# Top-k attention: the exponent moved into the transposed evacuations, a scale step on GpSimd, another order on ScalarE

## The chip, the cores and the metric

The kernel runs on one core of one Trainium2 chip. The metric is device time in microseconds (us): the median of three runs before the change is 5124.61 us (5120.05 to 5127.47).

## The reference

Two layers on an image of 2 x 256 channels x 48 x 48 (N = 2304 positions per image, B = 2). The first, which the change touches, is an attention block that keeps only the 64 largest scores of each row, followed by a projection and an MLP with batch norms; the second is full attention.

```python
q, k, v = heads(conv(x, Wq, bq)), heads(conv(x, Wk, bk)), heads(conv(x, Wv, bv))   # 8 heads of 32
scores = einsum('bhnd,bhmd->bhnm', q, k) * 32 ** -0.5
kth = top_k(scores, 64)[0][..., -1:]
masked = where(scores >= kth, scores, finfo.min)
o = einsum('bhnm,bhmd->bhnd', softmax(masked), v)
```

All arithmetic is float32.

## The kernel before, in words

In the first attention (`attention_top`, lines 273 to 756) a tile is 128 query rows against all 2304 keys. There are 18 tiles in a head of one image and 288 in all, worked on two at a time: a pair, 144 pairs, numbered u = 0 and u = 1 inside. Five engines run fixed instruction lists, written out by hand and held together by semaphores alone; each loops over heads, with the 18 pairs of a head written out inside.

What happens to one pair, in order of data:

1. TensorE: scores of a tile into PSUM (`score`, L366). ScalarE copies them to SBUF, into one of four slots of `scores_all` (`keep_scores`, L449).
2. VectorE: the 8 largest of each of 64 chunks of 36 scores (`chunk_tops`, 64 MAX8 per tile, L560), then `prepare` (L568 to L571). ScalarE makes a first guess from these (`guess_place`, L480 and L483), which VectorE turns into the 64th largest value in `select` (L585 to L616). `select` of one pair runs after the 8th chunk of the next pair's first tile, and `hand_on` after the 20th: it reads a doubt flag that TensorE counted (`count_doubts`, L393 and L395) and ScalarE copied (`keep_any`, L470), searches again if a row is doubtful (L637 and around it), and gives the k-th value on (`give_kth`, L691 and L692, which raises `kth_ready`).
3. ScalarE: a penalty that is zero for kept scores and huge for the others (`penalty`, L465), into `probs[u]`. GpSimd subtracts it from the scores, in place in `probs[u]` (L542).
4. ScalarE: the exponential of the tile with scale and minus the maximum as bias, summed along the row as it goes (`exponentials`, L453).
5. TensorE transposes the tile in five groups of at most four 128x128 blocks (`turn`, L376) through two PSUM banks; ScalarE copies each group to SBUF (`keep_turned`, L460); TensorE multiplies by V (`weigh`, L385) into four row quadrants; ScalarE copies these (L525), TensorE adds them up (`add_quadrants`, L404), ScalarE puts them into `o_top` (`finish`, L489). The division by the row sums comes in `project_out`.

ScalarE's round for pair p thus holds: both exponentials, two score copies of later tiles, ten evacuations, two penalties of pair p+1 and the small steps. A tile's `probs[u]` is free for the next penalty once its five groups are turned, and a slot of `scores_all` is free for a copy once the tile in it has been subtracted.

Of the kernel before, what the change touches and what calls it, by code (L numbers as in the profile page):

```python
# [19 lines left out]
F32 = mybir.dt.float32  # L20
# [6 lines left out]
P = 128  # L27
# [51 lines left out]
def constants(nc, ctx):  # L79
# [5 lines left out]
        "add_up": sb("add_up", [P, D]),  # L85
    }
    made = ctx.enter_context(nc.semaphore("constants_made"))
    Tally.semaphore = ctx.enter_context(nc.semaphore("waits_alone"))
    with nc.Block() as block:

        @block.gpsimd
        def _(pool):
            pool.memset(k["ident"][:, :], 0.0).then_inc(made, 1)
            pool.wait_ge(made, 1)
            pool.affine_select(out=k["ident"][:, :], in_=k["ident"][:, :], compare_op=ALU.not_equal,
                               fill=1.0, base=0, pattern=[[-1, P]],
                               channel_multiplier=1).then_inc(made, 1)

        @block.vector
        def _(dve):  # L100
            dve.memset(k["ones"][:, :], 1.0)
            dve.wait_ge(made, 2)

            for quadrant in range(4):
                rows = slice(D * quadrant, D * quadrant + D)
                dve.tensor_copy(k["add_up"][rows, :], k["ident"][rows, rows])
# [166 lines left out]
def attention_top(nc, cst, operands, q_parts, k_parts, v_all, o_all, sums, load_ahead):  # L273
# [5 lines left out]
    with ctx:  # L279
# [4 lines left out]
        v_s = [sb(f"v{n}", [P, MCH, D]) for n in range(2)]  # L284
# [25 lines left out]
        O_COL, FLAG_COL = PAIR, PAIR + 2 * D  # L310
# [8 lines left out]
        penalty_ready, masked_ready, probs_ready = sem("penalty_ready"), sem("masked_ready"), sem("probs_ready")  # L319
# [30 lines left out]
        def _(pe):  # L350
# [39 lines left out]
            def count_doubts(pair):  # L390

                pe.wait_ge(doubt_ready, pair + 1)
                pe.matmul(ps_o[0:1, FLAG_COL:FLAG_COL + 2], cst["ones"][:, 0:1], doubt[:, :], start=True, stop=True)  # L393
                for u in range(2):
                    last = pe.matmul(ps_o[0:1, FLAG_COL + 2:FLAG_COL + 3], cst["ones"][:, 0:1], doubt[:, u:u + 1],  # L395
# [3 lines left out]
            def add_quadrants(pair):  # L399
# [3 lines left out]
                for u in range(2):  # L403
                    last = pe.matmul(ps_o[:, O_COL + D * u:O_COL + D * u + D], parts[:, P * u:P * u + P],  # L404
# [4 lines left out]
            for s in range(1, 5):  # L409
                score(s, 0, s)  # L410
            count_doubts(0)
            with pe.Fori(0, HEADS) as h:
                for p in range(HEAD_PAIRS):
                    pair, tile = h * HEAD_PAIRS + p, h * HEAD_TILES + 2 * p
                    s = 2 * p
                    pe.wait_ge(probs_ready, tile + 1)
                    turn(s, 0, tile)
                    turn(s, 1, tile)
                    score(s + 5, h, tile + 5)
# [4 lines left out]
                    turn(s, 2, tile)  # L424
                    turn(s, 3, tile)
                    weigh(s, 1, tile)
                    turn(s, 4, tile)
                    weigh(s, 2, tile)
# [9 lines left out]
                    weigh(s + 1, 1, tile + 1)  # L438
                    turn(s + 1, 4, tile + 1)
                    for g in range(2, NTG):  # L440
                        weigh(s + 1, g, tile + 1)
                    add_quadrants(pair)
                    score(s + 6, h, tile + 6)

        @block.scalar
        def _(act):
# [4 lines left out]
            def exponentials(s, h, tile, parity):  # L451
                act.wait_ge(masked_ready, tile + 1)
                act.activation(probs[s % 2][:, :], probs[s % 2][:, :], ACT.Exp, scale=SCALE,  # L453
                               bias=minus_max[parity][:, s % 2:s % 2 + 1], accum_out=sums[:, s, cols(h, 1)]
                               ).then_inc(probs_ready, 1)

            def keep_turned(s, g, tile):
# [4 lines left out]
                               ACT.Copy).then_inc(turned_kept, 1)  # L462
# [5 lines left out]
            def keep_any(pair):  # L468
                act.wait_ge(doubt_counted, pair + 1)
                act.activation(any_doubt[:, :].bitcast(F32), ps_o[0:1, FLAG_COL:FLAG_COL + 3],  # L470
# [15 lines left out]
            def finish(s, h, pair):  # L486

                act.wait_ge(added, pair + 1)
                act.activation(o_all[:, s:s + 2, cols(h * D, D)],  # L489
                               ps_o[:, O_COL:O_COL + 2 * D].rearrange("p (u d) -> p u d", d=D),  # L490
                               ACT.Copy).then_inc(o_kept, 1)

            for s in range(4):
                keep_scores(s, s)
            for u in range(2):
                guess_place(u, 0, 0)
            keep_any(0)
            act.wait_ge(kth_ready, 1)
            for u in range(2):
                penalty(u, 0)  # L500
            guess_place(0, 1, 1)
            with act.Fori(0, HEADS) as h:
                for p in range(HEAD_PAIRS):
                    pair, tile, s, parity = h * HEAD_PAIRS + p, h * HEAD_TILES + 2 * p, 2 * p, p % 2
                    exponentials(s, h, tile, parity)
                    keep_scores(s + 4, tile + 4)
                    guess_place(1, pair + 1, 1 - parity)
                    keep_turned(s, 0, tile)
                    keep_turned(s, 1, tile)
                    exponentials(s + 1, h, tile + 1, parity)  # L510
                    keep_turned(s, 2, tile)
                    keep_turned(s, 3, tile)
                    keep_turned(s, 4, tile)
                    keep_scores(s + 5, tile + 5)
                    keep_any(pair + 1)
                    keep_turned(s + 1, 0, tile + 1)
# [998 lines left out]
```

## Time and profile before

| | |
|---|---|
| profiled execution | 5125.56 us, span 5123.8 us |
| median of three runs | 5124.61 us |
| PE busy | 4131.7 us (81%) |
| DVE busy | 4325.4 us (84%) |
| ACT busy | 4155.0 us (81%) |
| POOL busy | 1502.6 us (29%) |
| granted TensorE clock, mean | 0.832 |

The shares are over the whole program. The top-k attention takes the part of the span from about 110 to about 3250 us; in the page's 40 slices DVE is at 9 tenths or more in all but the first of those, and falls off behind them, so what bounds this stage has to be read inside it. PE is matmul, PEld weight load, DVE VectorE, ACT ScalarE, POOL GpSimd.

### The profile page before, as it was taken

Reading aid. Unit: us, or ns where it says so; the run is one execution under the profiler, and the core shown is the slowest. Engines: PE = TensorE matmul, PEld = TensorE weight load, DVE = VectorE, ACT = ScalarE, POOL = GpSimd, SP = SyncE. Lnnn points to the kernel's source line nnn. Section 1 sums busy time; section 2 is a strip of 40 time slices with the busy share of each in tenths; the row PEclk is TensorE's granted clock in tenths of the full one; section 3 lists DMA queues with packets and bytes.
Section 4 is the critical chain, followed back from the end, with each engine's and each line's share of the span. In section 5 each row is a group of like instructions: output and inputs, shape, how many; then the busy total and the mean of one; then the engine's idle time right before and its main releaser. Section 6 shows DMA issues by size and latency. Waiting matters only on the chain. (4 is left out here: it accounts for less than half of the span.)

```text
span 5123.8 us, 106951 instructions
## 1 busy us (share of the span) xinstructions
PE 4131.7 (81%) x32161; PEld 2787.5 (54%) x32161; DVE 4325.4 (84%) x25276; ACT 4155.0 (81%) x6082; POOL 1502.6 (29%) x362
## 2 busy tenths in 40 slices
PE   8577677776777677767777767899899999999999
PEld 4354444444444444544454444443567777777776
DVE  4999999999999999999999999430368888888886
ACT  2799799998999789989999899644268888888885
POOL 0344445544454444444444444200100000000000
PEclk9677777777777777777777777899799999999999
DMA  6000000000000000000000000200330111111112
GB/s 214 7 18 17 8 17 17 8 17 15 11 17 17 7 17 8 18 16 8 18 18 8 17 17 8 67 6 0 133 93 25 34 25 34 25 34 32 27 34 94
DMA packets 79597, 154.62 MB, mean 30 GB/s; under 512 B 8120, under 2 KB 49464, under 8 KB 73528
## 3 DMA queue, kind: packets, MB, share of 16 engines
q1 hardware_dynamic: 78904, 146.72, 10.1%
q8 instruction: 272, 4.46, 0.4%
q14 instruction: 421, 3.45, 0.2%
HBM read 99.50 MB, written 47.19 MB: 29 GB/s over the span
## 5 line engine op out<-in xcount | busy, mean ns | idle before, releaser
L542 POOL TENSOR_TENSOR a_probs<-a_scores,a_probs 128x2304 f32<-128x2304 f32 x288 | 1460.7, 5093 | 1671.3 <-ACT a_probs L465 1671.3
L560 DVE MAX8 a_top<-a_scores 128x8 f32<-128x36 f32 x18432 | 1831.6, 180 | 57.4 <-ACT a_scores L449 45.9
L376 PE MATMUL a_ps_t<-ident,a_probs 128*128 128x128 f32 x5184 | 965.2, 323 | 594.4 <-ACT a_probs_t L460 458.0
L376 PEld LDWEIGHTS a_ps_t<-ident,a_probs 128*128 128x128 f32 x5184 | 665.8, 162 | 884.4 <-ACT a_probs_t L460 597.8
L465 ACT ACTIVATE a_probs<-a_scores,a_steep_kth 128x2304 f32<-128x2304 f32 x290 | 641.2, 2211 | 183.5 <-DVE a_minus_max L692 183.5
L1292 DVE TENSOR_SCALAR_CACHE_REDUCE b_soft<-b_ps_s 128x2304 f32<-128x2304 f32 x288 | 735.0, 2552 | 26.5 <-PE b_ps_s L1151 8.5
L460 ACT ACTIVATE a_probs_t<-a_ps_t 128x512 f32<-128x512 f32 (+1 forms) x1440 | 725.8, 545 | 18.4 <-PE a_ps_t L376 6.2
L1167 PE MATMUL b_ps_t<-ident,b_soft 128*128 128x128 f32 x5184 | 727.0, 276 | 1.6 <-DVE b_soft_t L1298 0.6
L1167 PEld LDWEIGHTS b_ps_t<-ident,b_soft 128*128 128x128 f32 x5184 | 578.5, 140 | 170.3 <-ACT b_soft_t L1256 60.1
L453 ACT ACTIVATE a_probs<-a_probs,a_minus_max 128x2304 f32<-128x2304 f32 x288 | 637.9, 2215 | 30.5 <-issue 18.5
L366 PE MATMUL a_ps_s<-a_k_stack,a_q_ring 128*128 128x512 f32 (+1 forms) x1465 | 647.3, 601 | 15.9 <-ACT a_scores L449 11.1
L1249 ACT ACTIVATE b_soft<-b_soft,b_minus_max 128x2304 f32<-128x2304 f32 x288 | 637.9, 2215 | 8.2 <-DVE b_soft L1292 8.2
L449 ACT ACTIVATE a_scores<-a_ps_s 128x2304 f32<-128x2304 f32 x292 | 607.0, 2079 | 13.3 <-PE a_ps_s L366 13.3
L385 PE MATMUL a_ps_o<-a_probs_t,a_v 128*32 128x128 f32 x10368 | 575.7, 301 | 0.9 <-ACT a_probs_t L460 0.5
L1256 ACT ACTIVATE b_soft_t<-b_ps_t 128x512 f32<-128x512 f32 (+1 forms) x864 | 421.5, 523 | 166.3 <-PE b_ps_t L1167 166.1
L366 PEld LDWEIGHTS a_ps_s<-a_k_stack,a_q_ring 128*128 128x128 f32 x1465 | 431.9, 318 | 157.1 <-ACT a_scores L449 65.2
L1298 DVE COPY b_soft_t<-b_ps_t 128x512 f32<-128x512 f32 x576 | 394.0, 688 | 82.0 <-PE b_ps_t L1167 80.9
L1151 PE MATMUL b_ps_s<-b_k_stack,b_q_ring 128*128 128x512 f32 (+1 forms) x1440 | 444.1, 406 | 9.7 <-DVE b_soft L1292 5.0
L385 PEld LDWEIGHTS a_ps_o<-a_probs_t,a_v 128*32 128x32 f32 x10368 | 257.8, 114 | 229.3 <-issue 116.3
L1128 POOL COPY b_v<-v_all 128x576 f32<-128x576 f32 x16 | 10.6, 667 | 1260.5 <-PE b_ps_o L1186 1155.3
L1186 PE MATMUL b_ps_o<-b_soft_t,b_v 128*32 128x256 f32 x5184 | 368.4, 384 | 0.6 <-issue 0.6
L404 PE MATMUL a_ps_o<-add_up,a_parts 128*128 128x32 f32 x576 | 147.9, 396 | 264.3 <-ACT a_parts L525 264.3
(133 smaller groups left out, 4138.6 us busy)
## 6 DMA issues: line engine op xcount, KB each, us to landing
a_k_stack<-k_parts SPq DMA_DIRECT2D x72, 288.0 KB, 6.0
b_k_stack<-k_parts SPq DMA_DIRECT2D x72, 288.0 KB, 6.0
a_q_ring<-q_parts SPq DMA_DIRECT2D x294, 64.0 KB
b_q_ring<-q_parts SPq DMA_DIRECT2D x294, 64.0 KB
k_parts<-p_high SPq DMA_DIRECT2D x36, 256.0 KB, 2.1
k_parts<-p_rest SPq DMA_DIRECT2D x36, 256.0 KB, 2.1
q_parts<-p_high SPq DMA_DIRECT2D x36, 256.0 KB, 2.0
q_parts<-p_rest SPq DMA_DIRECT2D x36, 256.0 KB, 2.0
```

Of the source, the lines that this page charges most:

```text
L366: last = pe.matmul(ps_s[:, c:c + n], q_ring[pair % AHEAD_Q][:, P * (s % 2):P * (s % 2) + P], k_stack[b][:, c:c + n], start=True, stop=True)
L376: last = pe.transpose(ps_t[(NTG * s + g) % 2][:, P * m:P * m + P], probs[s % 2][:, P * (m0 + m):P * (m0 + m) + P], cst["ident"][:, :])
L385: last = pe.matmul(ps_o[rows, P * (s % 2):P * (s % 2) + P], v_s[s // MCH][:, m, :], probs_t[:, m, :], start=m < 4, stop=m + 4 >= MCH)
L449: act.activation(scores_all[:, s % 4, :], ps_s[:, 0:N], ACT.Copy).then_inc(scores_kept, 1)
L453: act.activation(probs[s % 2][:, :], probs[s % 2][:, :], ACT.Exp, scale=SCALE, bias=minus_max[parity][:, s % 2:s % 2 + 1], accum_out=sums[ ...
L460: act.activation(probs_t[:, m0:m0 + n, :], ps_t[(NTG * s + g) % 2][:, 0:n * P].rearrange("p (m q) -> p m q", q=P), ACT.Copy).then_inc(turn ...
L465: act.activation(probs[u][:, :], scores_all[:, 2 * parity + u, :], ACT.Relu, scale=-STEEP, bias=steep_kth[parity][:, u:u + 1]).then_inc(pe ...
L542: pool.tensor_tensor(probs[u][:, :], scores_all[:, 2 * (p % 2) + u, :], probs[u][:, :], ALU.subtract).then_inc(masked_ready, 1)
L560: last = dve.max(top8[s // 2 % 2][:, s % 2, c, :], scores_all[:, s % 4, CHUNK * c:CHUNK * c + CHUNK])
L1167: last = pe.transpose(ps_t[(NTG * s + g) % 2][:, P * m:P * m + P], soft[s % 3][:, P * (m0 + m):P * (m0 + m) + P], cst["ident"][:, :])
L1249: act.activation(soft[s % 3][:, :], soft[s % 3][:, :], ACT.Exp, scale=-1.0, bias=minus_max[s % 3][:, 0:1], accum_out=sums[:, s, cols(h + a ...
L1292: dve.tensor_scalar(soft[s % 3][:, :], ps_s[:, 0:N], -SCALE, None, ALU.mult, ALU.min, accum_out=minus_max[s % 3][:, 0:1]).then_inc(shifted ...
```

## The change

ScalarE's two exponentials of whole tiles go. The exponential is now taken while the transposed groups are evacuated (`ACT.Exp` in the place of `ACT.Copy`, ten instructions of the same shape). Since after the transposition a row's maximum is no longer one scalar per partition, GpSimd first adds minus the maximum and multiplies by the scale: after it has subtracted both tiles of a pair it runs a `tensor_scalar` over each. The row sums come from 32 columns of ones beside V: `weigh` has 64 stationary columns and two row halves in the place of 32 and four quadrants, and the sum travels with the output as a 33rd column to `project_out`, which reads it from there. The flag's counters move from `ps_o` into free columns of the scores' PSUM banks, so that TensorE's next `score` waits for `any_ready`. ScalarE's round is written anew: it begins with a wait for both subtractions and a score copy, then ten evacuations with the flag and the two penalties between them, and ends with a second score copy, behind a wait for the next pair's first subtraction.

```diff
@@ attention_top, tensor
                 for m in range(m0, m0 + n):
-                    rows = slice(D * (m % 4), D * (m % 4) + D)
+                    rows = slice(2 * D * (m % 2), 2 * D * (m % 2) + 2 * D)
                     last = pe.matmul(ps_o[rows, P * (s % 2):P * (s % 2) + P], v_s[s // MCH][:, m, :], probs_t[:, m, :],
-                                     start=m < 4, stop=m + 4 >= MCH)
+                                     start=m < 2, stop=m + 2 >= MCH)
...
-                    pe.wait_ge(probs_ready, tile + 1)
+                    pe.wait_ge(shifted_ready, tile + 1)
                     turn(s, 0, tile)
                     turn(s, 1, tile)
-                    score(s + 5, h, tile + 5)
...
                     weigh(s, 3, tile)
-                    pe.wait_ge(probs_ready, tile + 2)
+                    count_doubts(pair + 1)
+                    pe.wait_ge(shifted_ready, tile + 2)
                     turn(s + 1, 0, tile + 1)
                     weigh(s, 4, tile)
-                    count_doubts(pair + 1)
                     turn(s + 1, 1, tile + 1)
+                    weigh(s + 1, 0, tile + 1)
                     turn(s + 1, 2, tile + 1)
-                    weigh(s + 1, 0, tile + 1)
+                    pe.wait_ge(any_ready, pair + 2)
+                    score(s + 6, h, tile + 6)
...
                     add_quadrants(pair)
-                    score(s + 6, h, tile + 6)
+                    score(s + 7, h, tile + 7)
@@ attention_top, scalar
                act.activation(probs_t[:, m0:m0 + n, :],
                               ps_t[(NTG * s + g) % 2][:, 0:n * P].rearrange("p (m q) -> p m q", q=P),
-                               ACT.Copy).then_inc(turned_kept, 1)
+                               ACT.Exp).then_inc(turned_kept, 1)
...
-                    exponentials(s, h, tile, parity)
-                    keep_scores(s + 4, tile + 4)
-                    guess_place(1, pair + 1, 1 - parity)
-                    keep_turned(s, 0, tile)
-                    keep_turned(s, 1, tile)
-                    exponentials(s + 1, h, tile + 1, parity)
-                    keep_turned(s, 2, tile)
-                    keep_turned(s, 3, tile)
-                    keep_turned(s, 4, tile)
+                    wait_alone(act, masked_ready, tile + 2)
                     keep_scores(s + 5, tile + 5)
+                    for g in range(NTG):
+                        exponentials(s, g, tile)
                     keep_any(pair + 1)
-                    keep_turned(s + 1, 0, tile + 1)
-                    keep_turned(s + 1, 1, tile + 1)
+                    exponentials(s + 1, 0, tile + 1)
+                    exponentials(s + 1, 1, tile + 1)
                     act.wait_ge(kth_ready, pair + 2)
                     penalty(0, 1 - parity)
...
                     guess_place(0, pair + 2, parity)
+                    wait_alone(act, masked_ready, tile + 3)
+                    keep_scores(s + 6, tile + 6)
                     finish(s, h, pair)
+                    guess_place(1, pair + 2, parity)
@@ attention_top, gpsimd
                     for u in range(2):
-                        pool.wait_ge(penalty_ready, tile + u + 1)
+                        wait_alone(pool, penalty_ready, tile + u + 1)
                         pool.tensor_tensor(probs[u][:, :], scores_all[:, 2 * (p % 2) + u, :], probs[u][:, :],
                                            ALU.subtract).then_inc(masked_ready, 1)
+                    for u in range(2):
+                        wait_alone(pool, masked_ready, tile + u + 1)
+                        pool.tensor_scalar(probs[u][:, :], probs[u][:, :], minus_max[p % 2][:, u:u + 1], SCALE,
+                                           ALU.add, ALU.mult).then_inc(shifted_ready, 1)
```

GpSimd's list, one pair of the first head, before:

```order
L542 ISA
L542 TENSOR_TENSOR a_probs0<-a_scores,a_probs0 128x2304
L541 REGISTER_ALU
L542 TENSOR_TENSOR a_probs1<-a_scores,a_probs1 128x2304
L541 REGISTER_ALU
```

And now (the same place):

```order
L554 TENSOR_TENSOR a_probs0<-a_scores,a_probs0 128x2304
L75 REGISTER_ALU
L554 TENSOR_TENSOR a_probs1<-a_scores,a_probs1 128x2304
L558 TENSOR_SCALAR a_probs0<-a_probs0,a_minus_max0 128x2304
L558 TENSOR_SCALAR a_probs1<-a_probs1,a_minus_max0 128x2304
```

Two instructions of a whole tile each now stand between the second subtraction of a pair and the first of the next.

ScalarE's list at the end of one round and the beginning of the next, before (`a_top` holds the eight largest of each chunk, `a_parts` the weighed values):

```order
L525 ACTIVATE a_parts<-a_ps_o 128x256
L479 ISA
L480 ACTIVATE a_weighted,a_minus_first<-a_top80 128x128
L483 ACTIVATE a_compared,a_balance<-a_top80,a_minus_first 128x192
L489 ISA
L489 ACTIVATE o_top<-a_ps_o 128x2x32
L452 REGISTER_ALU
L453 ISA
L453 ACTIVATE a_probs0,sums_top<-a_probs0,a_minus_max1 128x2304
L448 REGISTER_ALU
L449 ACTIVATE a_scores<-a_ps_s 128x2304
```

And now (L460 is the score copy):

```order
L460 ACTIVATE a_scores<-a_ps_s 128x2304
L494 REGISTER_ALU
L495 ISA
L495 ACTIVATE o_top<-a_ps_o 128x2x33
L485 REGISTER_ALU
L486 ACTIVATE a_weighted,a_minus_first<-a_top80 128x128
L489 ACTIVATE a_compared,a_balance<-a_top80,a_minus_first 128x192
L75 REGISTER_ALU
L459 REGISTER_ALU
L460 ACTIVATE a_scores<-a_ps_s 128x2304
```

The whole-tile exponential is gone from the seam, and a score copy stands on either side of it.

## Rows read from the trace of the kernel before

**Rows 1.** Windows, 1000 to 2000 us: length, then each engine's busy us.

```profile
1000.00:2000.00 1000.00, 695.54 (x5780) 464.69 (x5781) 936.95 (x7468) 890.33 (x1320) 466.03 (x97) 0.75 0.06 14
```

**Rows 2.** Groups by line, 118 to 3245 us: busy, mean ns, idle before and releasers.

```profile
L560 DVE MAX8 a_top<-a_scores 128x8 f32<-128x36 f32 x18424 | 1830.8, 180 | 53.2 <-ACT a_scores L449 41.7 <-issue 10.8
...
L465 ACT ACTIVATE a_probs<-a_scores,a_steep_kth 128x2304 f32<-128x2304 f32 x287 | 634.6, 2211 | 183.5 <-DVE a_minus_max L692 183.5
...
L453 ACT ACTIVATE a_probs<-a_probs,a_minus_max 128x2304 f32<-128x2304 f32 x286 | 633.5, 2215 | 30.4 <-issue 18.5 <-POOL a_probs L542 7.5
...
L637 DVE TENSOR_SCALAR_CACHE_REDUCE a_scratch<-a_scores,a_bound 128x2304 f32<-128x2304 f32 x19 | 49.6, 2612 | 1.8
...
L585 DVE TENSOR_SCALAR a_factor<-a_balance 128x2 f32<-128x2 f32 x144 | 25.5, 177 | 0.6 <-ACT a_compared L483 0.6
```

**Rows 3.** One line's instructions, L571 (once per pair): count, min/median/max ns, first and last start.

```profile
L571 DVE TENSOR_REDUCE a_extremes<-a_top x144: 592/605/623, 130.3 to 3233.6; 128x4 f32<-128x256 f32 x144
```

**Rows 4.** Timeline of DVE, one pair: start, length, line, idle before in brackets.

```profile
1521.46 0.60 DVE L571 TENSOR_REDUCE a_extremes<-a_top 128x4 f32<-128x256 f32 x1
...
1523.08 0.17 DVE L585 TENSOR_SCALAR a_factor<-a_balance 128x2 f32<-128x2 f32 x1
1523.29 0.16 DVE L588 TENSOR_TENSOR a_guess<-a_factor,a_minus_first 128x2 f32<-128x2 f32 x1
...
1525.04 0.16 DVE L599 TENSOR_SCALAR a_place<-a_above_guess 128x2 f32<-128x2 f32 x1
...
1528.66 0.16 DVE L616 SCALAR_TENSOR_TENSOR a_doubt<-a_beyond,a_kth 128x2 f32<-128x2 f32 x1
...
1530.64 0.16 DVE L692 TENSOR_SCALAR a_minus_max<-a_extremes 128x2 f32<-128x2 f32 x1
...
1541.99 0.60 DVE L571 TENSOR_REDUCE a_extremes<-a_top 128x4 f32<-128x256 f32 x1
1542.77 0.88 DVE L560 MAX8 a_top<-a_scores 128x8 f32<-128x36 f32 x8 [0.18 <-ACT a_scores L449]
```

**Rows 5.** Timeline of ACT in the same pair.

```profile
1529.45 1.06 ACT L460 ACTIVATE a_probs_t<-a_ps_t 128x512 f32<-128x512 f32 x2
1530.84 2.21 ACT L465 ACTIVATE a_probs<-a_scores,a_steep_kth 128x2304 f32<-128x2304 f32 x1 [0.32 <-DVE a_minus_max L692]
```

**Rows 6.** Timeline of POOL in the same pair.

```profile
1533.13 10.13 POOL L542 TENSOR_TENSOR a_probs<-a_scores,a_probs 128x2304 f32<-128x2304 f32 x2 [10.39 <-ACT a_probs L465]
```

**Rows 7.** Timeline of PE in the same pair.

```profile
1524.32 0.43 PE L385 MATMUL a_ps_o<-a_probs_t,a_v 128*32 128x128 f32 x8
...
1527.04 0.64 PE L385 MATMUL a_ps_o<-a_probs_t,a_v 128*32 128x128 f32 x16
...
1529.10 0.66 PE L376 MATMUL a_ps_t<-ident,a_probs 128*128 128x128 f32 x4
1530.08 0.66 PE L376 MATMUL a_ps_t<-ident,a_probs 128*128 128x128 f32 x4 [0.32 <-ACT a_probs_t L460]
...
1540.71 1.97 PE L376 MATMUL a_ps_t<-ident,a_probs 128*128 128x128 f32 x8 [1.55 <-ACT a_probs L453]
```

**Rows 8.** Groups by line of POOL, whole span: busy, mean ns.

```profile
L1008 POOL TENSOR_SCALAR m_hid<-ident,m_norm 128x128 f32<-128x128 f32 x36 | 20.9, 602 | 370.8 <-DVE m_norm L1058 370.8
L538 POOL COPY a_v<-xs 128x576 f32 x16 | 10.7, 667 | 111.1 <-POOLq L531 111.1
...
L93 POOL MEMSET ident<- 128x128 f32 x1 | 0.2, 204 | 0.3 <-POOLq L1509 0.3
...
L1509 POOL MEMSET const-float32-1.0<- 128x1 f32 x1 | 0.1, 98 | 0.0
```

**Rows 9.** Timeline at 922 us, where V is copied on POOL.

```profile
922.11 0.69 POOL L538 COPY a_v<-xs 128x576 f32 x1
...
922.52 0.29 DVE L585 TENSOR_SCALAR a_factor<-a_balance 128x2 f32<-128x2 f32 x1
922.85 0.16 DVE L588 TENSOR_TENSOR a_guess<-a_factor,a_minus_first 128x2 f32<-128x2 f32 x1
```

More of the change, by code:

```diff
@@ L84, in constants @@
         "ones": sb("ones", [P, P]),
-        "add_up": sb("add_up", [P, D]),
+        "add_up": sb("add_up", [P, D + 1]),
     }
-    made = ctx.enter_context(nc.semaphore("constants_made"))
+    made, zeroed = ctx.enter_context(nc.semaphore("constants_made")), ctx.enter_context(nc.semaphore("ident_zeroed"))
     Tally.semaphore = ctx.enter_context(nc.semaphore("waits_alone"))
@@ L101, in _ @@
             dve.memset(k["ones"][:, :], 1.0)
[L102 to L106, printed above, removed]
+            dve.memset(k["add_up"][:, :], 0.0).then_inc(made, 1)
+            dve.wait_ge(made, 3)
+            for half in range(2):
+                values, total = 2 * D * half, 2 * D * half + D
+                dve.tensor_copy(k["add_up"][values:values + D, 0:D], k["ident"][values:values + D, values:values + D])
+                dve.tensor_copy(k["add_up"][total:total + D, D:D + 1], k["ident"][total:total + D, total:total + 1])
     return k
@@ L283, in attention_top @@
                                                operands.q_loaded)
-        v_s = [sb(f"v{n}", [P, MCH, D]) for n in range(2)]
+        v_s = [sb(f"v{n}", [P, MCH, 2 * D]) for n in range(2)]
         scores_all = sb("scores", [P, 4, N])
@@ L309, in attention_top @@
         ps_o = ctx.enter_context(nc.psum_tensor("a_ps_o", [P, BANK], F32))
[L310 removed]
+        flag_counts = ps_s[0:1, N:N + 3]
+        O_COL = PAIR
         v_ready = sem("v_ready")
@@ L392, in count_doubts @@
                 pe.wait_ge(doubt_ready, pair + 1)
-                pe.matmul(ps_o[0:1, FLAG_COL:FLAG_COL + 2], cst["ones"][:, 0:1], doubt[:, :], start=True, stop=True)
+                pe.matmul(flag_counts[:, 0:2], cst["ones"][:, 0:1], doubt[:, :], start=True, stop=True)
                 for u in range(2):
-                    last = pe.matmul(ps_o[0:1, FLAG_COL + 2:FLAG_COL + 3], cst["ones"][:, 0:1], doubt[:, u:u + 1],
+                    last = pe.matmul(flag_counts[:, 2:3], cst["ones"][:, 0:1], doubt[:, u:u + 1],
                                      start=u == 0, stop=u == 1)
@@ L403, in add_quadrants @@
                 for u in range(2):
-                    last = pe.matmul(ps_o[:, O_COL + D * u:O_COL + D * u + D], parts[:, P * u:P * u + P],
+                    first = O_COL + (D + 1) * u
+                    last = pe.matmul(ps_o[:, first:first + D + 1], parts[:, P * u:P * u + P],
                                      cst["add_up"][:, :], start=True, stop=True)
@@ L408, in _ @@
             score(0, 0, 0, first=True)
-            for s in range(1, 5):
+            for s in range(1, 4):
                 score(s, 0, s)
+            pe.wait_ge(scores_kept, 4)
             count_doubts(0)
+            pe.wait_ge(any_ready, 1)
+            score(4, 0, 4)
+            score(5, 0, 5)
             with pe.Fori(0, HEADS) as h:
@@ L449, in keep_scores, with exponentials @@
                 act.activation(scores_all[:, s % 4, :], ps_s[:, 0:N], ACT.Copy).then_inc(scores_kept, 1)
[L451 to L457, printed above, removed]
+            def exponentials(s, g, tile):
                 m0, n = TGROUPS[g]
@@ L488, in finish @@
                 act.wait_ge(added, pair + 1)
-                act.activation(o_all[:, s:s + 2, cols(h * D, D)],
-                               ps_o[:, O_COL:O_COL + 2 * D].rearrange("p (u d) -> p u d", d=D),
+                act.activation(o_all[:, s:s + 2, cols(h * (D + 1), D + 1)],
+                               ps_o[:, O_COL:O_COL + 2 * (D + 1)].rearrange("p (u d) -> p u d", d=D + 1),
                                ACT.Copy).then_inc(o_kept, 1)
-            for s in range(4):
+            for s in range(2):
                 keep_scores(s, s)
-            for u in range(2):
-                guess_place(u, 0, 0)
+            guess_place(0, 0, 0)
+            keep_scores(2, 2)
+            guess_place(1, 0, 0)
+            keep_scores(3, 3)
             keep_any(0)
             act.wait_ge(kth_ready, 1)
-            for u in range(2):
-                penalty(u, 0)
+            penalty(0, 0)
+            penalty(1, 0)
             guess_place(0, 1, 1)
+            act.wait_ge(masked_ready, 1)
+            keep_scores(4, 4)
+            guess_place(1, 1, 1)
             with act.Fori(0, HEADS) as h:
@@ L531, in _ @@
             pool.sem_inc(weighed, MCH + 1)
+            for n in range(2):
+                pool.memset(v_s[n][:, :, D:2 * D], 1.0).then_inc(ones_set, 1)
+            pool.wait_ge(ones_set, 2)
             with pool.Fori(0, HEADS) as h:
```

55 lines of the change are left out of this document (30 added, 25 removed).

## The prediction

> **What bounds the kernel now.** I read the windows first, then the groups by line inside the top-k stage, then one pair engine by engine. The windows [rows 1] show DVE 94% and ACT 89% busy there, POOL 47%: two engines near the bound, one with room. The groups say how much a freer ACT could give DVE: before its MAX8 it waited 41.7 us in all for ACT's score copies [rows 2]. ACT in turn waited 183.5 us for the k-th value, before its penalties [rows 2]. So DVE and ACT take turns.
>
> The stage repeats by pairs. L571 stands once in each: in a quiet stretch its starts are 1541.99 - 1521.46 = 20.53 us apart [rows 4]; over the 144 pairs the mean is (3233.6 - 130.3) / 143 = 21.70 us [rows 3]. The 143 x 1.17 = 167 us between the two belong mostly to the 19 pairs that search again (L637, [rows 2]). I call the distance the round, and forecast the round.
>
> **What the change takes from ACT.** Two exponentials of 2.2 us per pair go (L453, [rows 2]). The ten evacuations stay with Exp for Copy; I give them the same length, since a whole-tile Exp (2215 ns) and a whole-tile Relu (2211) from SBUF cost the same [rows 2]. That is 4.4 us of 20.5 off ACT. DVE's list is unchanged, and at best it loses its waits: 41.7 us over the program.
>
> **What it adds on POOL.** Two tensor_scalar of 128x2304 per pair. The trace has that operation at 128x128, 602 ns, and three slopes per further element: a memset, (204 - 98) / 127 = 0.83 ns; the V copy, 667 / 576 = 1.16 ns; the two-input subtraction, 10.13 / 2 / 2304 = 2.20 ns [rows 6, 8]. For 2176 more elements: 2.4, 3.1 or 5.4 us. I take 3.1: like the copy it reads one tensor and writes one.
> [...]
>
> **The new loop.** Penalty 0 of a pair, then on POOL both subtractions and scale 0, then turns and exponentials of tile 0, the flag, two groups of tile 1, and then penalty 0 of the next pair: ACT's list and POOL's list close this ring. Before, tile 0 went on to its exponential after one subtraction; now the second subtraction (5.1 us) and a scale stand in front of it. From the start of penalty 0 to the end of the second subtraction (1533.13 + 10.13 = 1543.26) is 1543.26 - 1530.84 = 12.42 us [rows 5, 6]. Scale 0: 3.1. Then PE and ACT:
> - two turns on a TensorE that has idled: 0.1 + 1.97 (at 1540.71, [rows 7]);
> - two steps of weigh and turn, 0.98 each (1530.08 - 1529.10 [rows 7]); a shorter one for the half group, 0.7; weigh 3, 0.5; the flag, 0.3;
> - turn 0.66, weigh 0.21 (0.64 - 0.43 for eight more records [rows 7]), turn 0.66, and half of 1.06 plus 0.1 for the evacuation [rows 5].
>
> That is 7.7 us; if a weigh with 64 columns in two halves costs twice one with 32 in four, another 5 x 0.21, so 7.7 to 8.7. The ring is 12.4 + 3.1 + 7.7 to 8.7 = 23.2 to 24.3 us, already over 20.53.
>
> **What GpSimd does to VectorE.** Select begins with L585, 1523.08 - 1521.46 = 1.62 us after L571, so in the next round at 1543.61: 0.35 us after POOL has finished at 1543.26 [rows 4, 6]. Until now the two lay side by side without touching; now POOL goes on for two scales. The one place where they touch is the V copy: there L585, 169 ns as a rule, lasts 0.29 us and ends at 922.81, just behind the copy's end at 922.80 [rows 9]; the mean of 177 over all pairs [rows 2] comes from few such cases. So a short DVE instruction on SBUF was held to the end of a POOL instruction; MAX8 was not: eight of them keep their pace at 1542.77 with POOL busy beside the first half [rows 4, 6]. Whether the forms with two tensors (L588 to L616) are held too, no row shows. Bounds: not held, then only L585 and L599 (same form) wait and the ring above decides; held, then select passes one or two instructions in each gap of POOL, and finishes behind the second scale. The nearest row, L585, was held, and I take held.
> [...]
>
> The sum: 12.4 to the end of the subtractions, 2 x 3.1 for the scales, 0.2 for what DVE slips in between; then from L599 to the end of L616, 1528.82 - 1525.04 = 3.8; then flag and first turn, 1529.10 - 1528.82 = 0.3, and turn, weigh, turn, evacuation as above, 2.2. Round: 25.1 us. If select is stuck from L588 on, 1528.82 - 1523.29 = 5.5 stands for 3.8: 26.8. With the scale at 2.4: 23.7.
>
> In the new round ACT's wait for the flag and the k-th value is what ends last, and POOL's run is what makes it late. The two queues that are moved past each other do little: the score copy at the round's head waits for the second subtraction but ends while scale 0 runs (a whole tile on ACT is 2.2 us [rows 2], scale 0 is 3.1), and the one at its tail waits for a subtraction that ends 7.4 us after penalty 0, before the guess that follows it could start. The flag's new PSUM place holds back one `score`, which hides behind penalty 0. The memsets of ones, the 33rd column and the wider add_up matrix are under a microsecond each, once or beside longer waits: nothing.
>
> Against the profiled run (5125.56 us, 1 us above the median): 143 x (25.1 - 20.53) = 653, less about 16 us of waits for scores that sit in a few long rounds and vanish (41.7 - 143 x 0.18 [rows 2, 4]): 5125.6 + 637 = 5763, said as 5760 us. Searching pairs lengthen alike, since the search comes behind the same select.
>
> **Rivals.**
> - *DVE is not held beyond L585 and L599.* The ring decides, 23.2 to 24.3. Searching pairs then hide it, so 124 rounds count: 5125.6 + 124 x 3.2 - 16 = 5510 us. For it: two-tensor forms are nowhere seen held. Against: L585.
> - *A slow scale.* At the subtraction's rate, 5.4 us, the round is 12.4 + 10.8 + 0.2 + 3.8 + 2.5 = 29.7: 5125.6 + 143 x 9.2 - 16 = 6420 us. For it: 602 ns for 128 elements is dear. Against: it has one tensor input.
> - *DVE stays the bound and loses its waits*, the other side: 5125.6 - 41.7 = 5084 us. It decides when scale 0 and the phase behind it take under 20.35 - 12.42 = 7.9 us together; with a scale of 2.4 TensorE and ACT would have to do in 5.5 what I count at 7.7, and select must not be held. For it: a busier TensorE may hold its clock, and a pair of turns at the faster one is nearly a microsecond less. Near the point where it tips lies no change.
>
> **How the numbers follow.** Held select 0.52; ring alone 0.25; slow scale, over 6150 us, 0.09; DVE still the bound 0.14, of which 0.09 is faster and 0.05 no change. So slower 0.86. Within 0.2% (10 us) counts as no change, about what a measurement of this kernel can tell. The likeliest case's own range is 5560 (scale at 2.4) to 6010 (stuck from L588). The range for 8 in 10 takes in the ring and stops short of the ends: 5140 to 6150 us.
>
> **What would show it.** In the profile after: tensor_scalar on POOL between 2.4 and 5.4 us; POOL busy some 16 us of each round; L571 starts about 25 us apart; DVE's short instructions in select several times longer, ending with POOL instructions; ACT idle mostly before the evacuations of tile 0 and at the flag. Wrong would be: rounds near 20.3 with DVE over 95% busy; select as short as before while POOL runs; a scale under 2 us.

## The result, and the profile after

The changed kernel takes 5592.74 us (median of 4 runs, 5589.16 to 5600.92) against 5125.99 us before (4 runs): a ratio of 1.0915, 95% interval 1.0899 to 1.0932. It is slower by 467 us. The result lies inside the forecast range (5140 to 6150); the forecast of 5760 was 167 us too high.

The first line of the page after, each engine's busy time:

```profile
PE 4357.1 (78%) x32166; PEld 3042.2 (54%) x32166; DVE 4821.0 (86%) x25277; ACT 3653.7 (65%) x5511; POOL 2122.6 (38%) x652
```

ACT gave up 4155.0 - 3653.7 = 501 us, POOL took on 620, and DVE, whose list is the same, is busy 496 us longer. That is no more work: an instruction that is held, that is, has begun and can't go on, counts as busy (the groups below show which). The windows from 1000 to 2000 us, in the columns of [rows 1]:

```profile
1000.00:2000.00 1000.00, 684.37 (x5147) 485.42 (x5143) 957.50 (x6631) 653.60 (x1015) 590.94 (x168) 0.77 0.05 12
```

DVE reads 96% where it read 94, though it does fewer pairs per millisecond: by the busy shares alone nobody would see what happened. The round is read from the once-per-pair line (L589 now, L571 in [rows 3]):

```profile
L589 DVE TENSOR_REDUCE a_extremes<-a_top x144: 602/616/639, 127.6 to 3684.4; 128x4 f32<-128x256 f32 x144
```

The mean is (3684.4 - 127.6) / 143 = 24.87 us, 3.17 more than in [rows 3]; 143 x 3.17 = 453 of the 463 us that the span grew by. The median round is 23.88 us (20.53 before). The 19 runs of L637 lie in 17 rounds; their median grew from 27.49 to 30.75 us, by 3.3 like the rest.

Groups by line after, 118 to 3700 us (busy, mean ns, idle before and releasers). L603, L606 and L612 are what L585, L588 and L594 were; L471 is the penalty, L466 the evacuation with Exp, L558 the scale, L397 the count of the doubt flag:

```profile
L466 ACT ACTIVATE a_probs_t<-a_ps_t 128x512 f32<-128x512 f32 (+1 forms) x1429 | 789.6, 554 | 753.1 <-PE a_ps_t L380 753.1
L471 ACT ACTIVATE a_probs<-a_scores,a_steep_kth 128x2304 f32<-128x2304 f32 x287 | 633.7, 2208 | 132.4 <-DVE a_minus_max L710 132.4
L558 POOL TENSOR_SCALAR a_probs<-a_probs,a_minus_max 128x2304 f32<-128x2304 f32 x286 | 622.2, 2191 | 0.0
L606 DVE TENSOR_TENSOR a_guess<-a_factor,a_minus_first 128x2 f32<-128x2 f32 x144 | 300.6, 2088 | 5.0
L612 DVE TENSOR_TENSOR a_beyond<-a_extremes,a_top 128x2 f32<-128x2 f32 x144 | 191.1, 1327 | 0.0
L603 DVE TENSOR_SCALAR a_factor<-a_balance 128x2 f32<-128x2 f32 x144 | 92.3, 641 | 0.0
L397 PE MATMUL a_ps_s<-a_doubt,ones 128*1 128x2 f32 x288 | 27.3, 165 | 17.3 <-DVE a_doubt L634 16.4
```

Three DVE instructions on two numbers per row now last 0.64, 2.09 and 1.33 us on average. In the pair of [rows 4] the first two took 0.17 and 0.16 us, and the third 0.15:

```profile
1524.20 0.15 DVE L594 TENSOR_TENSOR a_beyond<-a_extremes,a_top 128x2 f32<-128x2 f32 x1
```

But L397 says that TensorE waits for the selection's doubt only 16.4 us in all, while ACT waits 753 us for turned groups. One round shows why. DVE, without MAX8 (start, length):

```profile
1625.33 0.61 DVE L589 TENSOR_REDUCE a_extremes<-a_top 128x4 f32<-128x256 f32 x1
1626.63 0.67 DVE L603 TENSOR_SCALAR a_factor<-a_balance 128x2 f32<-128x2 f32 x1
1627.34 2.11 DVE L606 TENSOR_TENSOR a_guess<-a_factor,a_minus_first 128x2 f32<-128x2 f32 x1
...
1630.20 1.41 DVE L612 TENSOR_TENSOR a_beyond<-a_extremes,a_top 128x2 f32<-128x2 f32 x1
...
1632.24 0.16 DVE L617 TENSOR_SCALAR a_place<-a_above_guess 128x2 f32<-128x2 f32 x1
...
1635.87 0.16 DVE L634 SCALAR_TENSOR_TENSOR a_doubt<-a_beyond,a_kth 128x2 f32<-128x2 f32 x1
...
1637.80 0.16 DVE L710 TENSOR_SCALAR a_minus_max<-a_extremes 128x2 f32<-128x2 f32 x1
```

POOL in the same round:

```profile
1617.16 10.12 POOL L554 TENSOR_TENSOR a_probs<-a_scores,a_probs 128x2304 f32<-128x2304 f32 x2 [9.35 <-ACT a_probs L471]
1627.24 4.36 POOL L558 TENSOR_SCALAR a_probs<-a_probs,a_minus_max 128x2304 f32<-128x2304 f32 x2
```

PE, from the first turn to the one that releases the last evacuation ahead of the penalty:

```profile
1629.50 1.97 PE L380 MATMUL a_ps_t<-ident,a_probs 128*128 128x128 f32 x8 [2.36 <-POOL a_probs L558]
1631.40 1.12 PE L389 MATMUL a_ps_o<-a_probs_t,a_v 128*64 128x128 f32 x8
1632.45 1.12 PE L380 MATMUL a_ps_t<-ident,a_probs 128*128 128x128 f32 x4
1633.50 0.66 PE L389 MATMUL a_ps_o<-a_probs_t,a_v 128*64 128x128 f32 x8
...
1636.22 0.19 PE L397 MATMUL a_ps_s<-a_doubt,ones 128*1 128x2 f32 x2
...
1636.44 0.66 PE L380 MATMUL a_ps_t<-ident,a_probs 128*128 128x128 f32 x4
1637.02 0.44 PE L389 MATMUL a_ps_o<-a_probs_t,a_v 128*64 128x128 f32 x4
1637.39 0.66 PE L380 MATMUL a_ps_t<-ident,a_probs 128*128 128x128 f32 x4
```

ACT, the penalty 0 of this pair, the last evacuation ahead of the next one, and the next penalty 0:

```profile
1614.77 2.21 ACT L471 ACTIVATE a_probs<-a_scores,a_steep_kth 128x2304 f32<-128x2304 f32 x1
...
1638.09 0.60 ACT L466 ACTIVATE a_probs_t<-a_ps_t 128x512 f32<-128x512 f32 x1 [0.35 <-PE a_ps_t L380]
1638.58 2.21 ACT L471 ACTIVATE a_probs<-a_scores,a_steep_kth 128x2304 f32<-128x2304 f32 x1
```

L603 ends with the second subtraction, L606 with the first scale (1629.42), L612 with the second (1631.60). The doubt is there at 1636.03. But TensorE, from 1629.50 on without a gap, comes to count it only at 1636.22. So two chains run from penalty 0 to penalty 0 and arrive 0.2 us apart: the held selection, and the ring through the first scale and TensorE. The ring is last, by a hair: where TensorE does wait, as in all 144 rounds before, the count starts 0.06 to 0.09 us behind the doubt, and here 0.19. It is not so in every round: in 36 of the 144 the count starts 0.05 to 0.09 us behind the doubt, so there the selection is last; in the other 108 it starts 0.10 to 0.70 us behind. And the ring's first 4 us behind scale 0 run at a granted clock of 0.50 (windows; the column behind the engines is PEclk); TensorE had idled 2.36 us before:

```profile
1629.50:1633.50 4.00, 4.00 (x21) 3.01 (x21) 4.00 (x14) 1.25 (x3) 2.10 (x1) 0.50 0.08 29
1633.50:1638.50 5.00, 5.00 (x57) 3.51 (x56) 4.44 (x35) 2.76 (x6) 0.00 (x0) 1.00 0.01 2
```

### The profile page after: what moved, and what is told of

The parts are those of the page before. It is cut to its first block and busy times, and to the rows that moved or that the text cites. A ratio compares the mean times of both kernels' runs of the same rounds, so it can differ in the third digit from the quotient of the medians.

```text
span 5587.1 us, 107364 instructions
## 1 busy us (share of the span) xinstructions
PE 4357.1 (78%) x32166; PEld 3042.2 (54%) x32166; DVE 4821.0 (86%) x25277; ACT 3653.7 (65%) x5511; POOL 2122.6 (38%) x652
## 5 line engine op out<-in xcount | busy, mean ns | idle before, releaser
L578 DVE MAX8 a_top<-a_scores 128x8 f32<-128x36 f32 x18432 | 1830.6, 182 | 19.3 <-issue 15.3
L380 PE MATMUL a_ps_t<-ident,a_probs 128*128 128x128 f32 x5184 | 1044.2, 336 | 376.9 <-POOL a_probs L558 376.9
L466 ACT ACTIVATE a_probs_t<-a_ps_t 128x512 f32<-128x512 f32 (+1 forms) x1440 | 795.5, 554 | 758.7 <-PE a_ps_t L380 758.7
L389 PE MATMUL a_ps_o<-a_probs_t,a_v 128*64 128x128 f32 x10368 | 967.1, 311 | 130.6 <-ACT a_probs_t L466 130.6
L380 PEld LDWEIGHTS a_ps_t<-ident,a_probs 128*128 128x128 f32 x5184 | 690.5, 168 | 654.1 <-POOL a_probs L558 449.8
L389 PEld LDWEIGHTS a_ps_o<-a_probs_t,a_v 128*64 128x64 f32 x10368 | 608.6, 151 | 423.3 <-ACT a_probs_t L466 203.6
L370 PE MATMUL a_ps_s<-a_k_stack,a_q_ring 128*128 128x512 f32 (+1 forms) x1470 | 528.6, 505 | 366.5 <-ACT a_scores L460 361.9
L460 ACT ACTIVATE a_scores<-a_ps_s 128x2304 f32<-128x2304 f32 x293 | 612.0, 2089 | 285.0 <-POOL a_probs L554 253.5
L471 ACT ACTIVATE a_probs<-a_scores,a_steep_kth 128x2304 f32<-128x2304 f32 x290 | 640.3, 2208 | 132.4 <-DVE a_minus_max L710 132.4
L558 POOL TENSOR_SCALAR a_probs<-a_probs,a_minus_max 128x2304 f32<-128x2304 f32 x288 | 626.5, 2190 | 0.0
L370 PEld LDWEIGHTS a_ps_s<-a_k_stack,a_q_ring 128*128 128x128 f32 x1470 | 347.9, 257 | 448.0 <-ACT a_scores L460 377.5
L409 PE MATMUL a_ps_o<-add_up,a_parts 128*128 128x33 f32 x576 | 96.3, 293 | 269.2 <-ACT a_parts L530 269.2
```

The lines of the kernel that those rows point to most:

```text
L370: last = pe.matmul(ps_s[:, c:c + n], q_ring[pair % AHEAD_Q][:, P * (s % 2):P * (s % 2) + P], k_stack[b][:, c:c + n], start=True, stop=True)
L380: last = pe.transpose(ps_t[(NTG * s + g) % 2][:, P * m:P * m + P], probs[s % 2][:, P * (m0 + m):P * (m0 + m) + P], cst["ident"][:, :])
L460: act.activation(scores_all[:, s % 4, :], ps_s[:, 0:N], ACT.Copy).then_inc(scores_kept, 1)
L466: act.activation(probs_t[:, m0:m0 + n, :], ps_t[(NTG * s + g) % 2][:, 0:n * P].rearrange("p (m q) -> p m q", q=P), ACT.Exp).then_inc(turne ...
L471: act.activation(probs[u][:, :], scores_all[:, 2 * parity + u, :], ACT.Relu, scale=-STEEP, bias=steep_kth[parity][:, u:u + 1]).then_inc(pe ...
L558: pool.tensor_scalar(probs[u][:, :], probs[u][:, :], minus_max[p % 2][:, u:u + 1], SCALE, ALU.add, ALU.mult).then_inc(shifted_ready, 1)
```

## The experiments

Unless more runs are named, a time is one run, with before at 5121 to 5126 us beside it; the four runs of the changed kernel lie 12 us apart, so a smaller difference than that between single runs tells nothing. "Round" is a run's median distance. The theory after the first reading: the held selection and the ring are two limits of nearly the same length. The rival: only one of them is a limit, and the other is along for the ride.

**The hold by itself.** Before, with two scales on a tile that nobody waits for:

```diff
+                    for u in range(2):
+                        wait_alone(pool, dummies, 2 * (h * HEAD_PAIRS + p) + u + 1)
+                        pool.tensor_scalar(idle_tile[:, :], idle_tile[:, :], 1.0, SCALE,
+                                           ALU.add, ALU.mult).then_inc(dummies, 1)
```

> The kernel before, with two tensor_scalar of 128x2304 more per pair on GpSimd, behind the subtractions, on a tile that nobody reads or waits for. Theory 'held select' (GpSimd's run holds VectorE's short instructions, whoever needs its result): the round goes from 20.5 to about 23.5 us (end of the subtractions 12.4, two scales 4.4, from there 0.7 + 3.8 of select, 2.0 to the k-th value), the program to about 5550 us. Theory 'ring' alone (only work that someone waits for costs time): 5126 us, no change.

5501.17 us: the round went from 20.53 to 23.26 (medians). No instruction waits for the added work, and 'ring' alone (5126) is out. DVE and POOL in one round:

```profile
1596.45 1.88 DVE L591 TENSOR_SCALAR a_factor<-a_balance 128x2 f32<-128x2 f32 x1
...
1599.29 1.34 DVE L600 TENSOR_TENSOR a_beyond<-a_extremes,a_top 128x2 f32<-128x2 f32 x1
```

```profile
1596.20 2.11 POOL L548 TENSOR_SCALAR a_idle_tile<-a_idle_tile 128x2304 f32<-128x2304 f32 x1
1598.50 2.12 POOL L548 TENSOR_SCALAR a_idle_tile<-a_idle_tile 128x2304 f32<-128x2304 f32 x1 [0.19 <-POOL a_idle_tile L548]
```

Both end with the scale that runs (1598.31, 1600.62). Holding the selection costs 2.7 us a round where nothing else has changed; 5550 was expected.

**Which GpSimd work holds which form.** The same place, with memsets, which read nothing:

```diff
+                    for u in range(2):
+                        wait_alone(pool, dummies, 2 * (h * HEAD_PAIRS + p) + u + 1)
+                        pool.memset(idle_tile[:, :], 1.0).then_inc(dummies, 1)
```

> The kernel before, to whose GpSimd list two memsets of a whole idle tile (128x2304, nobody waits for them) are added behind the two subtractions of each pair, where the changed kernel has its scales. A memset reads nothing and writes as much as a scale does; estimated from the scales it should last about 2 us. With two scales on an idle tile in the same place the kernel took 5501 us, all of it from VectorE's short instructions being held. Theory (a VectorE instruction with two tensors is held by what a GpSimd instruction reads, one with a single tensor by any GpSimd instruction): only the first short instruction of the selection (one tensor) is held, to the end of a memset; the round grows by 0.3 to 1.6 us, about 5250 us (5150 to 5350). Rival A (every form is held by any GpSimd instruction): 5450 to 5500 us, as with the scales. Rival B (a memset holds nothing): 5126 us, and the short instructions keep their 0.16 us.

5299.47 us, round 21.84. DVE, then POOL:

```profile
1578.11 1.64 DVE L590 TENSOR_SCALAR a_factor<-a_balance 128x2 f32<-128x2 f32 x1
...
1580.69 0.16 DVE L599 TENSOR_TENSOR a_beyond<-a_extremes,a_top 128x2 f32<-128x2 f32 x1
...
1581.53 0.39 DVE L604 TENSOR_SCALAR a_place<-a_above_guess 128x2 f32<-128x2 f32 x1
```

```profile
1577.70 2.01 POOL L548 MEMSET a_idle_tile<- 128x2304 f32 x1
1579.87 2.02 POOL L548 MEMSET a_idle_tile<- 128x2304 f32 x1 [0.15 <-POOL a_idle_tile L548]
```

Of the one-tensor forms, the two `TENSOR_SCALAR` (L590, L604) wait for the memsets' ends: L590 ends at 1579.75 us and the first memset at 1579.71, L604 at 1581.92 and the second at 1581.89; over the 144 rounds they take 1.56 and 0.37 us on average, against 0.18 and 0.16 in the kernel before. L597, with one tensor as well, is not held (436 ns, 435 before). L599, with two tensors, passes in the middle of the second memset in 0.16 us, where a scale held it 1.34. Why a memset holds the one form and not the other, no row shows. In the changed kernel the same swap, a memset of an idle tile for each scale, has no result: beside its other buffers there is no room for that tile in SBUF (9984 bytes of each partition, 5312 left).

**The hold shortened, the ring as it was.** The changed kernel, second scale cut to one column:

```diff
-                        pool.tensor_scalar(probs[u][:, :], probs[u][:, :], minus_max[p % 2][:, u:u + 1], SCALE,
+                        n = N if u == 0 else 1
+                        pool.tensor_scalar(probs[u][:, 0:n], probs[u][:, 0:n], minus_max[p % 2][:, u:u + 1], SCALE,
...
```

> The changed kernel with the second tile's scale cut to one column (the rest of that tile is not scaled). 'Ring': the second scale is not on it, the round stays at 23.8 us, about 5590 (less 0 to 20). 'Held select': the second hold, 1.3 us at L612, goes, and the round falls by it to 22.5, about 5400.

5589.62 us, round 23.91: nothing, where 'held select' expected 5400. The second two-tensor form (L612 above) is back at 0.16 us, the doubt is there 1.5 us before its count (median), and the time is where it was, so the ring without that hold keeps the round.

**The ring shortened, the hold as it was.** Twice. First a weigh of the width of before, with no row sums:

```diff
-                    rows = slice(2 * D * (m % 2), 2 * D * (m % 2) + 2 * D)
-                    last = pe.matmul(ps_o[rows, P * (s % 2):P * (s % 2) + P], v_s[s // MCH][:, m, :], probs_t[:, m, :],
+                    rows = slice(D * (m % 4), D * (m % 4) + D)
+                    last = pe.matmul(ps_o[rows, P * (s % 2):P * (s % 2) + P], v_s[s // MCH][:, m, 0:D], probs_t[:, m, :],
...
```

> The changed kernel with 32 stationary columns in four quadrants in weigh, as before (the row sums are then not computed). Ring: five weighs of 0.66 us become 0.43, the ring falls by 1.2 to 22.6, and the held select sets the round at 23.2 to 23.4: 5500 to 5530 us. If the wider weigh were hidden: 5590.

5564.92 us, round 23.66: some 28 us less, where 5500 to 5530 was expected. Then extra matmuls that keep TensorE's clock up (42 a round, and 26; without them the granted clock is 0.84 on average):

```diff
+            def keep_busy(n):
+                for _ in range(n):
+                    pe.matmul(ps_t[0][:, 0:P], cst["ident"][:, :], cst["ones"][:, :], start=True, stop=True)
```

> The changed kernel with 42 matmuls of 128x128 per pair on TensorE, into a free PSUM bank, in the stretches where it waits before a pair's first turn. Ring theory, with the slow clock as its last term: the first turns and weighs run at full clock (1.97 + 1.12 + 1.10 become 1.09 + 0.66 + 0.66), the ring falls to 22.0 us, and then the held select sets the round, at 23.2 (the run with idle scales) to 23.4: 5500 to 5530 us. If the clock has no part in it: 5590.

> The changed kernel with 26 extra matmuls of 128x128 in each round (7 before the first score, 11 before the flag's count, 8 before the first turn), where 42 of them had delayed the first turn themselves. Nothing of the computation is left out. Theory (two limits lie side by side: the ring over TensorE with its slow first 4 us, 23.85 us, and the held selection, 23.6 to 23.7): the ring falls below the selection, and the selection keeps the round at 23.6 to 23.7; 5565 to 5580 us, with TensorE now waiting for the doubt of the selection in most rounds. Rival (the selection held by GpSimd is no limit of its own, the ring alone decides): rounds near 22, about 5330 us.

5604.62 us with 42 (granted clock 0.973): a miss. The extra work itself delayed the first turn by 0.9 us (3.09 us behind the second subtraction in the typical round, 2.22 without it), and even so the count still waited for the doubt in 120 of 144 rounds. 5585.69 us with 26 (0.951). The wait for the doubt, narrow weigh first, 26 matmuls second:

```profile
L397 PE MATMUL a_ps_s<-a_doubt,ones 128*1 128x2 f32 x290 | 27.6, 165 | 90.3 <-DVE a_doubt L634 89.2
```

```profile
L397 PE MATMUL a_ps_s<-a_doubt,ones 128*1 128x2 f32 x288 | 27.3, 165 | 135.4 <-DVE a_doubt L641 134.4
```

From 16.4 us to 89 and 134: once the ring is shorter, TensorE waits for the selection at once, and the round stays at 23.7 to 23.8 (the time with 26 matmuls is 6 us over what was expected). The hold is a limit of its own. With the second scale cut, the ring alone kept the round; so one limit alone, of either kind, is out. The expected 5500 to 5530 had taken the round from the run with idle scales, 23.26. The doubt is as late there (21.4 us behind penalty 0, median; 21.3 with the narrow weigh), but from the count to the next penalty 0 it took 1.84 us there and 2.34 here, where TensorE has a turn, a weigh and a turn to do before the last evacuation ahead of it.

**Both shortened.** Both scales cut to one column (`probs[u][:, 0:1]`); the same with the 42 matmuls; the same with 18:

> The changed kernel with both scales cut to one column (the tiles are not scaled). 'Ring': it shortens by 2.2 - 0.5 = 1.7 us, the round to 22.1, about 5350. 'Held select': nothing is held any more and VectorE sets the round at 20.3 to 20.5, about 5110.

> The same matmuls in the kernel with both scales cut to one column. Ring with clock: every round is like the short ones of that kernel, 21.6 us, so 5590 - 143 x 2.2 = about 5275 us. If the clock has no part: 5527 as without them. VectorE's own 20.3 us stay out of reach, since the score copy at the head of ScalarE's round stands on the ring.

> The changed kernel with both scales cut to one column and with 18 extra matmuls of 128x128 in each round (7 before the first score, 9 before the flag's count, 2 before the first turn), into a PSUM bank that a turn overwrites later; the scale and the maximum are thus left out, and so the output's values are not the attention's. It repeats the run with both scales cut with fewer extra matmuls, so that they should be over before the subtraction that releases the first turn. Theory (the rounds of that run stood at 23.85 us because TensorE worked at half its granted clock for the first 4 to 7 us behind its wait): most rounds fall to the 21.6 us of its few fast ones, about 5275 us, and the granted clock is over 0.95. Rival (the clock has no part; the order of ScalarE's list sets the round): 5527 us, unchanged, with rounds of 23.85.

5527.11, 5536.14 and 5375.94 us. The first gained 66 us of the 467, and both theories missed it. Its first evacuation starts 1.2 us earlier than in the changed kernel (2.17 us behind the second subtraction in the typical round, in place of 3.37; the score copy at the head of ACT's round ends at 2.27), but the count for the doubt no earlier (8.98 and 9.03). In the second the extra matmuls stood in the way of the scores and of the first turn (at 3.10 us in place of 0.30). The third shows where the gain goes. Two rounds of it, with the same work behind the same release, start at 844.13 and 865.74 us and last 21.61 and 23.05 us. Their windows from the first weigh behind the first pair of turns to the end of the half group's turn, faster round first:

```profile
848.92:852.22 3.30, 3.30 (x34) 2.28 (x34) 3.27 (x22) 1.63 (x3) 0.00 (x0) 1.00 0.03 10
870.51:875.29 4.78, 4.78 (x34) 3.28 (x34) 3.96 (x28) 1.64 (x3) 0.00 (x0) 0.65 0.02 8
```

And that weigh in the one and in the other:

```profile
848.92 0.66 PE L389 MATMUL a_ps_o<-a_probs_t,a_v 128*64 128x128 f32 x8 [1.42 <-ACT a_probs_t L473]
...
870.51 1.12 PE L389 MATMUL a_ps_o<-a_probs_t,a_v 128*64 128x128 f32 x8 [1.42 <-ACT a_probs_t L473]
```

The same 34 matmuls in 3.30 us at full clock and in 4.78 at a mean of 0.65: the clock is the 1.4 us between the rounds. 67 of 143 rounds were under 22 us here (granted clock 0.945 on average), 17 of 143 without the extra matmuls (0.816). So of the 1.9 us by which scale 0 is shorter in the first run, 0.7 went to the score copy at the head and the 1.2 that reached the first evacuation to a slower TensorE: in a typical round the 7 us from the first turn on have a granted clock of 0.50 (2147.60 to 2154.60 us), in the changed kernel 0.70 (2141.25 to 2148.25). The size that I expected (5275) was missed, since half the rounds stayed slow. And even the fast rounds, 21.6 us, are 1.1 over before's 20.53, with no form held but the first, for some 0.4 us, by the second subtraction (mean 0.59 us), and the doubt at least 0.15 us ahead of its count in every round: about that much the new order and the wider weigh cost at full clock.

**The change without its scales.** Before's order on PE and ACT, Exp with the plain factor in the evacuations, the ones beside V, no maximum subtracted (so only for scores whose exponential stays finite). Against the kernel before:

```diff
-                    exponentials(s, h, tile, parity)
+                    wait_alone(act, masked_ready, tile + 1)
...
-                               ACT.Copy).then_inc(turned_kept, 1)
+                               ACT.Exp, scale=SCALE).then_inc(turned_kept, 1)
```

> Exponent in the evacuations without any scale on GpSimd: the Exp takes the scale factor itself and the maximum is not subtracted (the softmax is the same as long as no score is near the overflow of the exponential). TensorE and ScalarE keep the order of the kernel before, a tile is turned as soon as it is subtracted. Ring: tile 0 no longer waits for the second subtraction, the ring falls under VectorE's own work; nothing runs on GpSimd during select. VectorE sets the round at 20.2 us: 5126 - 143 x 0.3 - 16 = about 5065 us. Rival, that a hidden cost of the exponent in the evacuations or of the 64 columns stays: 5126 or more.

5037.08 us (median of 5 runs, 5033.64 to 5037.9; before 5126.46), ratio 0.9826, interval 0.9812 to 0.9839. Its median round is 20.00 us. 5065 was expected. This version is 1.7% faster than the kernel before, by 89 us. Not all of that is the exponent in the evacuations: without a maximum DVE also has one short instruction less per pair (what L692 was), and from the start of the one before it to the next MAX8 it takes 0.08 us in place of 0.15, an estimated 144 x 0.07 = 10 us.

**The scales in that version.** Each right behind its own subtraction (the maximum's instruction on DVE is back, and the first turn of a tile waits for its scale):

```diff
+                        wait_alone(pool, masked_ready, tile + u + 1)
+                        pool.tensor_scalar(probs[u][:, :], probs[u][:, :], minus_max[p % 2][:, u:u + 1], SCALE,
+                                           ALU.add, ALU.mult).then_inc(shifted_ready, 1)
```

> The variant without any scale on GpSimd (exponent in the evacuations with the plain factor, the order of TensorE and ScalarE as in the kernel before; 5037 us) plus the two scales, put right behind the subtraction of their own tile (subtract 0, scale 0, subtract 1, scale 1), with the first turn of each tile waiting for its scale. Nothing of the computation is left out. It asks whether the loss comes from the scales as such or from the changed kernel's order of the lists. Theory (the scales as such: GpSimd's run from the first subtraction to the last scale is 14.5 us and holds the selection, which is the head of the next round): the short instructions of the selection are held to the end of the second subtraction and of the second scale; rounds of 23 to 24.5 us, 5480 to 5680 us. Rival (the order alone is to blame: both subtractions before any exponent, and a score copy at both ends): rounds of 20.3 to 20.8, 5080 to 5150 us.

5556.6 us, round 23.68. The groups of the two held forms and of the doubt's count:

```profile
L589 DVE TENSOR_SCALAR a_factor<-a_balance 128x2 f32<-128x2 f32 x144 | 340.2, 2363 | 0.7 <-ACT a_compared L483 0.6
...
L598 DVE TENSOR_TENSOR a_beyond<-a_extremes,a_top 128x2 f32<-128x2 f32 x144 | 204.2, 1418 | 0.0
```

```profile
L397 PE MATMUL a_ps_o<-a_doubt,ones 128*1 128x2 f32 x290 | 27.5, 165 | 455.7 <-DVE a_doubt L620 455.7
```

Here TensorE waits 456 us for the doubt: the held selection alone sets the round. In before's order the scales cost 5556.6 - 5037.1 = 520 us, nearly the 556 by which the changed kernel is behind that version: the hold is enough by itself. But so is the new order, with its slow clock: with both scales cut to one column, where no scale holds anything (L606 and L612 take 0.19 and 0.17 us), it took 5527.11, 490 us behind that version (339 with the 18 matmuls). The two losses don't add up, since the two chains run side by side.

## Why the prediction was right and where it was wrong

**Right.** The direction, the mechanism and its place. All three held forms ended with a POOL instruction, the two-tensor ones included. For these the prediction had no row: its one row, L585 beside the V copy, is a one-tensor form, and that the others would be held as well was my estimate. MAX8 was not held (mean 182 ns, 180 before). The lists closed the ring as described, and the median round is 3.35 us longer. That the result lies in the range says little by itself, since the range holds the ring alone (5510) as well; what tells is the runs in which one chain was shortened. The prediction had the two chains at 25.1 and 23.2 to 24.3 us; that they came out within 0.2 us of each other is an accident of their lengths.

**The mis-sized term: the scale.** 3.1 us was taken, 2.19 measured, under the lower bound of 2.4 as well. The base was wrong, not the slope: L1008's 602 ns for 128 columns [rows 8] is no base for this form, which took 269 ns for one column in the run with both scales cut. (2190 - 269) / 2303 = 0.83 ns per column is the memset slope that I had set aside for the copy's. The two scales of the round above took 4.36 where the sum had 6.2: 1.84 of the 25.1. In the other direction the sum left out the two instructions of L615 between L612 and L617: 1632.24 - 1631.60 = 0.64 in place of 0.2, so the two errors partly cancel. With every term as that round shows it, the predicted chain is 12.51 + 4.36 + 0.64 + 3.79 + 0.41 + 2.14 = 23.85; the round took 1638.58 - 1614.77 = 23.81. On the predicted frame, 5125.6 + 143 x (23.81 - 20.53) - 16 gives 5579, 14 under the result.

**The step that failed: "ACT's wait for the flag and the k-th value is what ends last".** It is late, but in most rounds not the last: in the one above the doubt is there 0.2 us before TensorE comes to count it, and the next penalty 0 starts behind an evacuation, not behind the k-th value. The ring took 12.5 + 2.2 + 9.1 = 23.8, its last part 0.4 over the upper bound of 8.7. The wide weigh cost what that bound allowed (0.66 for eight records in place of 0.43); on top, the second weigh and turn ran at granted clock 0.50, 2.10 us in place of 0.98 plus 0.2. The forecast had put the slow clock on the first pair of turns alone.

**The rivals.** "DVE is not held beyond L585 and L599" had the right ring (23.2 to 24.3), but its premise failed (L606 and L612 were held, to 2.09 and 1.33 us), and its claim that searching pairs hide the ring was wrong: they grew by 3.3 us. The slow scale is out at 2.19. "DVE stays the bound" is out by its own condition: scale 0 and the phase behind it had to take under 7.9 us together and took 2.2 + 9.1 = 11.3; nor did TensorE hold its clock there (0.50 in the first 4 us).

**What was costed at nothing.** The waits for scores that should vanish did: 41.7 us in [rows 2], and after it MAX8's idle time has no releaser but "issue", 15.3 of 15.7 us. The score copy at the head of ACT's round delays nothing here, as predicted: it ends 0.1 us behind scale 0, and the first evacuation starts 1.1 us later. With the scale cut to one column it stands ahead of the first evacuation. Exp in the evacuations was given the length of Copy and took 554 ns on average, 545 before.

## What to carry to other kernels

GpSimd work on SBUF is not free because GpSimd is idle (two scales a pair that nobody waits for took this program from 5122 to 5501 us): look which short VectorE instructions fall beside it, and whether they lie on the path that closes the loop. Price the hold by putting the same GpSimd work on a tile that nobody waits for, before building anything on it. Where two chains of a loop are within a few tenths of a microsecond, removing one shows little or nothing, and only the experiment that shortens both, or lengthens one alone, tells what each costs.

## What the runs showed of the hardware that was not expected

- A one-tensor VectorE form was held by a memset as well (L590 in the run with idle memsets, 1.64 us for 0.17), while a two-tensor form (L599) passed beside one in 0.16 us.
- The same 128x2304 on GpSimd: memset 2.02 us (idle memsets), `tensor_scalar` with two operations 2.11 to 2.19, subtraction of two tensors 5.08.
- Neighbouring rounds of one program, with the same list behind the same release, had TensorE at 1.00 and at a mean of 0.65 of its clock; why one round was granted more than the next stays open.
